# The token sums taken through VectorE's ring in eight steps, and their PSUM bank given to the exponentials from key block 3

## What was changed

Before, all 96 token matmuls gather in bank 7 as one accumulation, from block 8 to about 48; VectorE copies the result to integers (`tok_i`), and only then does bank 7 join the ring of the exponentials. After, two tiles (12 matmuls) make one `tok` step that writes a slot of VectorE's ring; VectorE copies the first of the eight into `tok_sum` in SBUF, adds the other seven to it, and turns the last sum into integers. Bank 7 joins the exponentials' ring with the last routing piece (`slots` 13), at block 3, after VectorE has read the tiles' owners from it. GpSimd's buffers for tile t now come free when the pair with tile t - 4 is done. The eight steps are spread over the same blocks 8 to 50, the last near block 45.

```diff
--- before.py
+++ after.py
@@ -108,7 +108,7 @@
         for c in range(NCH):
             scores += strips(g, c)
         score_goals.append((4 * (key_blocks.index((g, NCH - 1, 0)) - 2), len(scores)))
-    tokens = [("tok", t) for t in range(NT)] + [("tokens",)]
+    tokens = [("tok", u) for u in range(NT // 2)]
     token_goals = [(0, 0), (4 * TOKENS_FROM, 0), (4 * TOKENS_TO, len(tokens))]
     ready = NT - TPC
     ends = projections(range(ready))
@@ -188,7 +188,7 @@
 
     bank_of, last_in, free, n = {}, {}, [4, 5], 0
     for step in order:
-        if step[0] == "tokens":
+        if step == ("slots", SLOT_PIECES - 1):
             free.insert(0, 7)
         elif for_scalar(step):
             b = free.pop(0)
@@ -206,7 +206,7 @@
 
 def for_vector(step):
 
-    return step[0] in ("mx", "mt", "ot", "oT", "oM")
+    return step[0] in ("mx", "mt", "ot", "oT", "oM", "tok")
 
 
 def parity(group):
@@ -339,6 +339,7 @@
         slot_i = sb("slot_i", [P, NT, TOPK], U32)
         tok_i = sb("tok_i", [P, SLOT_TILES], U32)
         slot_w = sb("slot_w", [P, SLOT_TILES])
+        tok_sum = sb("tok_sum", [P, SLOT_TILES])
 
 
         QK = turned[:, :].bitcast(BF16)
@@ -383,7 +384,7 @@
             var_ready root_ready scales_ready xn_ready qk_ready xT_psum xT_ready proj_done rope_done proj_read act_ready hm_ready hT_psum hT_ready
             shared_done shared_added terms_made terms_turned terms_read terms_stored ones_made ones_in
             sig_exp pick_ready counted counts_read ranked ranks_read owner_ready owner_psum owner_row_ready plan_ready slots_ready
-            routed weights_stored hot_made hot_used tok_ready slot_w_made
+            routed weights_stored hot_made tok_ready slot_w_made
             vector_bank_full vector_bank_read scalar_bank_full scalar_bank_read
             v4_ready mcat_ready pv_done o_read
             exp_x_psum exp_x_ready gu_done gate_ready exp_h_ready exp_hT_psum exp_hT_ready y_done y_read weights_in written""".split()
@@ -563,7 +564,7 @@
             gp.wait_ge(s["slots_ready"], 1)
             for t in range(NT):
                 if t >= HOT:
-                    gp.wait_ge(s["hot_used"], t - HOT + 1)
+                    gp.wait_ge(s["vector_bank_full"], D_AT["tok", (t - HOT) // 2] + 1)
                 for j in range(TOPK):
                     gp.tensor_scalar(lo_hot[t % HOT][:, j, :], count_from_1[:, :], lo1[:, t, j:j + 1], None, ALU.is_equal)
                     last = gp.tensor_scalar(hi_hot[t % HOT][:, j, :], count_from_0[:, :], hi[:, t, j:j + 1],
@@ -996,9 +997,17 @@
                         V.tensor_tensor(o_all[:, TPC * c:TPC * (c + 1), g * GW:(g + 1) * GW].rearrange("p t (h d) -> p t h d", d=DH),
                                         o4[:, :, :, 0:DH], rden[:, :, :].unsqueeze(3).to_broadcast([P, TPC, HG, DH]),
                                         ALU.mult).then_inc(s["vector_bank_read"], 1)
-                    elif step[0] == "tokens":
-                        dve.wait_ge(s["hot_used"], NT)
-                        V.tensor_copy(tok_i[:, :], gu_bank[:, 0:SLOT_TILES]).then_inc(s["tok_ready"], 1)
+                    elif step[0] == "tok":
+                        u = step[1]
+                        dve.wait_ge(s["vector_bank_full"], n + 1)
+                        dve.drain()
+                        if u == 0:
+                            V.tensor_copy(tok_sum[:, :], ring[:, 0, 0:SLOT_TILES]).then_inc(s["vector_bank_read"], 1)
+                        else:
+                            V.tensor_tensor(tok_sum[:, :], tok_sum[:, :], ring[:, 0, 0:SLOT_TILES], ALU.add).then_inc(s["vector_bank_read"], 1)
+                        if u == NT // 2 - 1:
+                            dve.drain()
+                            V.tensor_copy(tok_i[:, :], tok_sum[:, :]).then_inc(s["tok_ready"], 1)
 
             attend(opening)
             shared_add(NT - 1)
@@ -1135,7 +1144,7 @@
                         if A_BANK[step][1] is not None:
                             pe.wait_ge(s["scalar_bank_read"], A_BANK[step][1] + 1)
                         elif A_BANK[step][0] == 7:
-                            pe.wait_ge(s["tok_ready"], 1)
+                            pe.wait_ge(s["owner_row_ready"], 1)
                         else:
                             pe.wait_ge(s["terms_read"], 2 * NT)
                     if step[0] == "mx":
@@ -1210,14 +1219,13 @@
                             last = mm(ring[:, 0, 0:D], otT[t % 2][:, c, :], wout[:, c, :], start=c == 0, stop=c == DC - 1)
                         last.then_inc(full, 1)
                     elif step[0] == "tok":
-                        t = step[1]
-                        if t == 0:
-                            pe.wait_ge(s["owner_row_ready"], 1)
-                        pe.wait_ge(s["hot_made"], t + 1)
-                        for j in range(TOPK):
-                            last = mm(gu_bank[:, 0:SLOT_TILES], lo_hot[t % HOT][:, j, :], hi_hot[t % HOT][:, j, :],
-                                      start=t == 0 and j == 0, stop=t == NT - 1 and j == TOPK - 1)
-                        last.then_inc(s["hot_used"], 1)
+                        u = step[1]
+                        for t in (2 * u, 2 * u + 1):
+                            pe.wait_ge(s["hot_made"], t + 1)
+                            for j in range(TOPK):
+                                last = mm(ring[:, 0, 0:SLOT_TILES], lo_hot[t % HOT][:, j, :], hi_hot[t % HOT][:, j, :],
+                                          start=t == 2 * u and j == 0, stop=t == 2 * u + 1 and j == TOPK - 1)
+                        last.then_inc(full, 1)
                     elif step[0] == "counts":
                         pe.wait_ge(s["pick_ready"], 4)
                         pe.wait_ge(s["terms_read"], 2 * NT)
```

## The computation

```python
xn = layernorm(x)
qkv = xn @ Wqkv.T                 # 16 heads of 16
q, k = rope(q), rope(k)
attn = softmax(causal(q @ k.T * scale)); a = (attn @ v) @ Wout.T
scores = sigmoid(xn @ gate_w.T)   # 32 experts in 8 groups; best 4 groups, best 6 experts
w = picked / sum(picked) * 2.5
y = sum over the 6 picked e of w_e * (silu(xn @ w11[e].T) * (xn @ w33[e].T)) @ w22[e].T
shared = (silu(xn @ sw1.T) * (xn @ sw3.T)) @ sw2.T
out = x + a + y + shared
```

## Where the time went without the edit

| | before |
|---|---|
| time, median of 3 runs | 907.65 us (906.76 to 915.72) |
| the profiled execution: time, span | 914.75 us, 913.0 us |
| PE matmul busy | 836.4 us, 92% |
| VectorE busy | 605.6 us, 66% |
| ScalarE busy | 497.1 us, 54% |
| GpSimd busy | 505.1 us, 55% |
| chain of work that ended last | PE 68%, issue 14%, DVE 10%, ACT 2% |

### Profiler output for the unedited kernel

One profiled execution on the slowest core, in us unless ns is written; L12 is line 12 of the kernel. 1 busy time (PEld: TensorE's weight loads), 2 busy tenths in 40 slices (PEclk: granted clock), 3 DMA queues, 4 the chain that ended last, 5 costly groups with the idle time before them and its releaser, 6 DMA issues.

```text
span 913.0 us, 17558 instructions
## 1 busy us (share of the span) xinstructions
PE 836.4 (92%) x5281; PEld 455.5 (50%) x5282; DVE 605.6 (66%) x1179; ACT 497.1 (54%) x1214; POOL 505.1 (55%) x651
## 2 busy tenths in 40 slices
PE   5799977698989998989999999998999999999997
PEld 2466644233343433368888887773343343433444
DVE  2677776888876686755555555555788777888322
ACT  3556523155556655635444544456676756667672
POOL 3566640499989302046666666626878888810000
PEclk9999987799999999999999999999999999999999
DMA  7025554610000212037777777774585555510011
GB/s 222 1 78 175 172 175 138 165 32 19 1 19 1 67 44 64 1 102 229 234 234 227 225 244 229 140 140 71 74 170 87 72 90 72 88 18 1 13 35 47
DMA packets 81986, 96.15 MB, mean 105 GB/s; under 512 B 13030, under 2 KB 73446, under 8 KB 81894
## 3 DMA queue, kind: packets, MB, share of 16 engines
q0 software_dynamic: 19968, 31.47, 19.1%
q1 hardware_dynamic: 45033, 46.80, 17.3%
q10 hardware_dynamic: 16896, 16.78, 5.4%
HBM read 61.11 MB, written 33.82 MB: 104 GB/s over the span
## 4 chain that ended last, share of the span: by engine, by line
PE 68%; issue 14%; DVE 10%; SPq 2%; ACT 2%; DVEq 1%; DMA 1%; POOLq 1%; POOL 1%; ACTq 0%
PE bank L1190 13%; PE bank L1173 13%; PE vector_banks L1149 11%; PE vector_banks L1268 7%; DVE mpart L955 7%; PE vector_banks L1041 5%; PE vector_banks L1062 4%; PE bank L1281 3%; PE bank L1062 3%; PE bank L1041 2%; PE vector_banks L1210 2%; PE bank L1078 2%; PE bank L1176 1%; PE vector_banks L1152 1%; ACT probs L710 1%
## 5 line engine op out<-in xcount | busy, mean ns | idle before, releaser
L955 DVE TENSOR_REDUCE mpart<-vector_banks 128x2 f32<-128x1024 f32 (+3 forms) x320 | 330.7, 1062 | 100.8 <-PE vector_banks L1149 58.2
L710 ACT ACTIVATE probs<-bank 128x512 f32<-128x512 f32 (+3 forms) x428 | 213.5, 537 | 136.7 <-PE bank L1176 64.7
L1173 PE MATMUL bank<-turned 99*128 99x512 bf16 (+3 forms) x640 | 207.2, 355 | 17.4 <-ACT probs L710 5.3
L587 POOL DMA_INDIRECT turned<-normed_rows,tok_i x128 | 125.6, 981 | 138.6 <-PE vector_banks L1041 85.1
L1149 PE MATMUL vector_banks<-turned 96*128 96x512 bf16 (+3 forms) x640 | 185.3, 360 | 12.8 <-DVE mpart L955 12.2
L602 POOL DMA_INDIRECT res<-expert_rows,slot_i x96 | 148.9, 1551 | 43.3 <-issue 28.6
L1173 PEld LDWEIGHTS bank<-turned 99*128 99x128 bf16 x640 | 58.9, 97 | 186.2 <-ACT probs L710 86.6
L710 ACT ACTIVATE at_first<-bank 128x512 f32<-128x512 f32 (+3 forms) x212 | 106.2, 532 | 74.4 <-PE bank L1176 35.6
L1268 PE MATMUL vector_banks<-xn_all,probs 128*128 x512 | 136.3, 389 | 3.0 <-issue 1.3
L1190 PE MATMUL bank<-probs,V 128*32 128x512 f32 (+3 forms) x856 | 102.2, 549 | 0.0
L1268 PEld LDWEIGHTS vector_banks<-xn_all,probs 128*128 128x128 f32 x512 | 87.8, 191 | 16.0 <-issue 7.7
(11 more groups left out here) (152 smaller groups left out, 967.8 us busy)
## 6 DMA issues: line engine op xcount, KB each, us to landing
expert_rows<-probs ACTq DMA_DIRECT2D x32, 512.0 KB
term_rows<-at_first SPq DMA_DIRECT2D x96, 128.0 KB
turned<-term_rows SPq DMA_DIRECT2D x32, 384.0 KB, 5.0
xn_all<-wexp SPq DMA_DIRECT2D x32, 384.0 KB
normed_rows<-xn_all SPq DMA_DIRECT2D x4, 512.0 KB, 5.5
turned<-normed_rows,tok_i POOLq DMA_INDIRECT x128
out<-res SPq DMA_DIRECT2D x16, 128.0 KB, 1.7
res<-x SPq DMA_DIRECT2D x1, 1536.0 KB, 9.2
```

The source lines that it names most:

```text
L587: gp.indirect_dma_start(xg[:, n % XR, :], None, xn_dram, bass.IndirectOffsetOnAxis(ap=tok_i[:, n:n + 1], axis=0)).then_inc(rows_in[n % XR] ...
L710: A(PT[v // 2 % 6][:, v % 2, 0:width], bank[A_BANK[step][0]][:, 0:width], ACT.Exp).then_inc(s["scalar_bank_read"], 1)
L955: V.tensor_reduce(mpart[:, t % TPC, 2 * j:2 * j + 2, p], ring[:, :, 0:w], AX.X, ALU.max).then_inc(s["vector_bank_read"], 1)
L1173: last = mm(ring[:, 0:CH - off], k_turned(parity(g), slice(0, KM), h, kb * P, P), q_turned(slice(0, KM), h, c * CH + off, CH - off), start ...
```

## Expected

No engine alone was the limit ahead of the experts; in-order PE's handshakes stretched blocks. Bank -8, ring entries +3, old copy's wait -1 gave about -6 us; -5 was taken off 907.65: 902.7 us, range 896 to 910.

## Measured

New time over old: 0.9963, so close to no change.

The changed kernel takes 905.56 us (median of 20 runs), the kernel before beside it 908.03 us (20 runs). The ratio is 0.9963, with a 95% interval of 0.9949 to 0.9978: 3.3 us faster by the ratio. Timed a second time, the ratio was 0.9952 (0.9927 to 0.9976). One of the 20 runs of the changed kernel took 1196.21 us at a mean granted clock of 0.68, where the other 19 show 0.96 to 0.98, and is left out of the ratio. The forecast was 902.7 us in a range of 896 to 910, with 0.71 on a move of at most 1%.

What follows compares the result with a forecast made beforehand.

Steps and rivals of the forecast that it cites:

- The comparison that carried the forecast: Attention, 16 blocks: group 0 with two banks 54 us, group 2 with three 48; token matmuls explain about 3 of 6.
- the price: Exponentials ahead of the experts: a third bank saves 0.18 us a block, 8 us over 45 blocks.
- The cost of the ring: VectorE's ring: eight added entries, each a drain and an add between reduces, cost 3 us in all.
- the wait on the old copy of the sums: Score load's 0.93 us wait for VectorE's old copy of the token sums goes, counted as -1 us.
- The price of one entry: Each token entry in VectorE's ring costs 0.4 us, including PE getting a ring slot first.
- the entries cost most in the blocks with three strips: Most of the entries' 3 us falls in blocks 8 to 23, where three strips a block keep VectorE busiest.
- earlier tokens pay nothing: The first gather comes earlier, but only eight go ahead of the experts, so it gains nothing.
- The other side: VectorE's ring paces early blocks, the bank only moves the wait, eight round trips of about 1 us show: 916 us.
- The forecast's own sum: Whole kernel: -8 for the bank, +3 for ring entries, -1 for the old copy's wait, about -6 us.
- that last step: Whole kernel: took -5 us off 907.65 instead of the summed -6, giving 902.7 us.

Runs made afterwards that it cites:

- the ring alone: Changed kernel with token sums in VectorE's ring, but bank 7 joining the exponentials at block 48 as before: ratio 1.0024 to the kernel before, median 913.54 us.

## Looking back

### Why the kernel became only 0.4% faster, and why the forecast held

**The main cause.** The third bank for the exponentials between blocks 3 and 48 gives about 6.6 us, and the token sums in VectorE's ring take back 2.2 us. Shown by one edit: with the sums in the ring but bank 7 joining at block 48 as before, the kernel took 1.0024 times the time before (913.54 us), with the bank as in the change 0.9952 times (907.67 us) on the same chip. The two medians differ by 5.9 us, and the intervals of the ratios leave some 3 us on either side of the 6.6. Over 20 runs each the change measured 0.9963, 905.56 us beside 908.03.

**The comparison that carried the forecast was sound.** It set the 16 full blocks of group 0, chunk 3 (two banks, 54 us) beside the same blocks of group 2 (three banks, 48 us), took off about 3 us for the token matmuls in the first, and so priced a third bank at 0.18 us a block. It counted seven tiles of token matmuls in the first stretch, where the trace has six, but six at 0.50 us are the 3 us that it took off, and with two banks all the way the blocks of group 2 took 51.6 us, 2.8 less than the 54.4 of group 0 before. With bank 7 left out of the exponentials for the whole kernel it took 32.3 us more, 0.21 us a block over 157 blocks, and group 2, chunk 3, rose from 48.2 to 51.6 us. In chunk 3 of group 0 the bank gave 3.7 us in 16 blocks, 0.23 a block.

**The blocks to which the price doesn't apply.** The forecast gave 0.18 us to all 45 blocks, 8 us; measured were 6.6. The times alone can't tell these two apart, the stretches can: they gave 6.6 us from chunk 1 to group 1's chunk 0, 0.16 a block, and a loss of 1.4 ahead of them. The price came from blocks with two strips of maxima; of blocks 3 to 23 most have three (blocks 3 to 12 all). In chunk 1, with three strips a block and VectorE busy 89% of the stretch (74% in chunk 3), the bank gave 0.3 us in eight blocks: the score loads waited 3.9 us less for ScalarE, and the strips 1.5 us more for VectorE. In chunk 2, where two blocks of three have three strips and VectorE is busy 81%, it gave 2.1 us in twelve blocks, nearly the full price. In chunk 0 the change is 1.4 us longer than with the ring alone, where the bank should have helped. Over all profiles that stretch took 44.0 to 45.0 us with the bank joining at block 3 (three profiles) and 42.5 to 43.4 without it in the ring (four), so the loss is real, about 1.7 us by the means, and no term of the forecast had it. PE stands there 1.68 us before its first score matmul in bank 7, because VectorE has not yet read the tiles' owners from that bank. With the join moved to block 8 that wait went and the stretch was 0.4 to 1.3 us shorter, but two profiles of one kernel differ there by 1 us, and the ratio (0.9947) can't be told from the change's. With the join at block 3 the granted clock was 0.50, the level of 1.2 GHz, from 175 to 185 us, in all three profiles, where the kernel before had 0.95 and 0.70 in one profile and 1.00 and 0.66 in the other, the ring alone 0.80 and 0.66, and the join at block 8 0.66 and 0.50. Whether the wait just ahead keeps the clock low, and how the loss divides between the two, was not settled.

**The cost of the ring.** The forecast put 3 us on it (eight entries of 0.4 us), less 1 us for the wait on the old copy of the sums: 2 us net, and 2.2 (0.3 to 4.1) were measured. So the net holds, within an interval that would also hold nearly nothing or twice as much; by the stretches from the end of chunk 0 to the end of group 1's chunk 2 it was 2.3 us, against the second profile of the kernel before. The price of one entry doesn't hold as well: with sixteen entries of one tile instead of eight of two, the same matmuls and only more entries, the stretch of attention ahead of the experts grew by 5.7 us, 0.72 us an entry, and the kernel lost its whole gain (ratio 1.0018). The add that VectorE makes is 0.29 us; what grew besides is the time that PE, which runs in order, stands before a slot that VectorE hasn't read: the token matmuls' own waits for VectorE rose to 11.8 us from 5.1 (PE and its loads both counted; in the loads alone to 8.3 from 3.8). That the entries cost most in the blocks with three strips came out for the first eight and not for their doubling: with the ring alone 1.6 of the 2.3 us fell in chunk 1, and with eight more entries chunk 1 grew by 0.3 us, chunk 2 by 2.3, chunk 3 by 1.7. The two numbers, 0.27 net and 0.72, differ by what the old scheme also cost (sixteen steps and a wait of 0.93 us for the copy) and by which bank ring PE runs with; how they divide wasn't measured.

**The rest of it.** That earlier tokens pay nothing was right: the tokens were ready at 328.3 us instead of 339.6, and from the end of the early blocks to the end of group 1's last chunk, with all the experts between, it took 282.3 us against 281.9 (279.1 against 279.8 in the first profiles). With the ring alone they were ready at 332.5, 7 us earlier than before, and the kernel was no faster. The other side, every round trip at 1 us and a bank worth nothing (916 us), came nearer to the price of an entry and was wrong on the bank. The forecast's own sum was -6 us, and it took -5; that last step had no term behind it, and the range of 896 to 910 held the time before as well. What bears the sum out are the two single edits, 6.6 and 2.2 us against the 8 and 2 of the forecast, and not that the time fell into the range.

**A busy PE is no limit.** With two banks all the way, PE's busy time in group 2, chunk 3, is 48.93 of 51.6 us, with three 46.31 of 48.2, for the same 343 matmuls: here busy time grows with the waiting. The Trainium skill, in Perfetto Trace Analysis, Identifying the Most-Contended Engine, says that matmul busy share is not a good measure of how close a kernel is to the roofline, and to take MFU and the busy share of the weight loads instead. The trace agrees: the matmuls' busy share is 96% with three banks and 95% with two, and the loads' falls from 38% (18.43 of 48.2 us) to 35% (17.93 of 51.6) when the kernel gets slower. The Trainium skill, in PSUM — Partial Sum Buffer, Specifications (TRN2), gives eight banks of 512 float32 values for each partition. This kernel uses all eight, four for VectorE's ring, two or three for the exponentials, one for the products with V, so bank 7 had to be taken from another use.

**The profile misled by 6 us.** The first profile before had one stall of all engines, labelled issue, near 345 to 352 us, and the first comparison of spans showed 9.7 us. In the second profile of the same kernel the stall was gone, and those eight blocks took 24.7 us instead of 30.8, as with the change (24.2). Nothing of it belongs to the change: none of the seven other profiles, before or changed, shows that stall.

### What to carry to other kernels

Price a buffer from two stretches of the same work that differ only in it, then ask stretch by stretch which wait ends last: a third bank was worth 0.2 us a block where PE waited for ScalarE, and next to nothing (0.3 us in eight blocks) where VectorE, busy 89%, was the next to be waited for. A small step put into a ring can cost more than its own instruction on the engine that reads it, here 0.29 us of add against 0.72 us of time, so put few and large ones in. A bank that joins a ring brings the last reader of its old use along as a wait, here 1.7 us before the first use.

### What the runs showed of the hardware

A stall with no releaser in the profile held PE (1.7 us), ScalarE (2.7 us) and VectorE (2.8 us) at about the same time in one profile out of two of the same kernel. It fell beside GpSimd's first gathers; the cause was not tested. Otherwise stretches repeat closely: the four chunks between the ends of chunk 0 and of group 1's chunk 0 took 140.0 us in one profile of the change (189.1 to 329.1) and 140.1 in the other (188.9 to 329.0), and 143.7 in both of the kernel before. What varies lies around them: the end of chunk 0 was anywhere from 183.5 to 189.1 us over all eight profiles, and the stretch with the experts took from 279.1 to 283.5 us in the seven that have three banks there, each a swing as large as the change is worth or larger. The end of chunk 0 varies in part with the form of the kernel, as told above.
